# Window attention with an MLP on one core: first scores moved into Q's projection, T1 moved ahead of the turned maxima, and the spread of the sums made to wait for the reads of positions

## The chip, the core and the metric

The kernel runs on one core of a Trainium2 chip. The metric is the device time of one execution in microseconds (us). The core's engines run side by side and meet at semaphores: TensorE (PE; its weight loads stand as PEld), VectorE (DVE), ScalarE (ACT), GpSimd (POOL) and SyncE (SP). POOL and SP also issue transfers (DMAs), each in the order of its own program: a wait at the head of such a program holds up everything behind it.

## What is computed

The reference is a transformer block on an input x of 8 images of 32 x 32 tokens with 384 channels: a layer norm, attention in windows of 14 x 14 tokens (the image is padded to 42 x 42, so there are 9 windows) with 12 heads of 32 channels, a projection with the residual, and then layer norm, an MLP 384 to 1536 to 384 with an exact gelu, and a second residual. The scores of a window get a relative position term, which is itself a product of the queries:

```
attn  = einsum("bqc,bkc->bqk", q * scale, k)
rel_h = einsum("bhwc,hkc->bhwk", r_q, Rh)      # r_q: the queries as 14 x 14
rel_w = einsum("bhwc,wkc->bhwk", r_q, Rw)
attn  = softmax(attn + rel_h[..., :, None] + rel_w[..., None, :])
out   = einsum("bqk,bkc->bqc", attn, v)
```

All arithmetic is in 32 bits. Matmul operands are split into a high part and a small rest, so that a product takes three matmuls.

## The kernel before, in words

Stage 1 is norm and attention, stage 2 the projection and the MLP. Only stage 1 is changed. It goes through 8 images of three **groups** of four heads, 24 groups in all (numbered 0 to 23 here; the first, middle and third group of an image). A group has two **slots** of two heads. While a group's attention is computed, everything for the next group is made between its pieces: one group's first half (`first`) holds the projections of the next group's Q, K and V (`qkv`, 9 matmuls of 512 columns for each half of the tokens: q0, q1, v0, v1, k0, k1) and its products of queries and position table (`positions`: T0 to T4).

The order on every engine is written out by hand. On PE a group runs: q0, q1, scores of pair 0 of the first slot, T0, scores of pair 1, T4, then v0 and v1 with the scores of pairs 2 to 5, the maxima of the slot turned (`turn_max`, called M), T1, T2, T3, the scores of the second slot with k0 and k1 between them, and then the softmax and the values of both slots (`columns`, `values`). In the fourth, fifth and sixth piece of the first slot's softmax come the three transposes R0, R1, R2 (`turn_rel`, L282), in which the position terms of the next group are turned; the V tiles of the next group are turned in the second slot, and in the middle group the next image as well (`turn_x`).

All of q0 to v1, T0 to T4, M, R0 to R2 and the turned tiles use one pair of PSUM banks, `pa`, in strict alternation. The lists `BEFORE_MAX` and `AFTER_MAX` say in which order: a use may begin when the use two places before it has been read out (L-numbers of the profile: Q and K by ACT L490 and then DVE L685, V by ACT L496, T0 to T3 by ACT L504, T4 by L507, M by L515, R by DVE L695 and L697). The scores alternate between two banks of `ps`, each freed by a reduction on DVE (`maxima`, L714). DVE takes the reductions and the read-outs in one written order, too: q0, q1, the first slot's reductions, the second slot's, K, in the middle group of all images but the last the norm of the next image (`normalise`, L640), the turned positions (`rel_out`, L695 and L697), the division of the finished group's output by its sums (`divide`, L725), the V tiles.

The position terms take a way through DRAM: the T read-outs (ACT) are written out by SP in two halves (`windows_out`, L182; the first half behind T1, the second behind T3), read back at a slant by SP in three reads (`windows_in`, L191 twice and L194, semaphore s_rr), and a rest goes the same way on POOL (L790, L204). R0 waits for both. From R2's read-out SP copies the turned positions into the operand of the scores (`place_rel`, L901, `Xs<-RT`), behind the store of the finished group's output (L917, which waits for `divide`) and the copies of Q (L890). The first scores of the next group wait for these copies.

The sums of the finished group go SP to DRAM (L912), and POOL reads them back spread over 128 partitions (`spread`, L798, `R<-sums`, 512 KB); `divide` waits for this. On POOL the spread stands behind the rest's reads, and behind the spread stand, in the middle group, the two instructions that make the next image's reciprocal deviation (`rstd`, L783 and L785, for which `normalise` waits), and then the copies of K (L823).

Of the kernel before, what the change touches and what calls it, by code (L numbers as in the profile page):

```python
# [40 lines left out]
FAR = -(2.0 ** 100)  # L41


BEFORE_MAX = ["q0", "q1", "T0", "T4", "v0", "v1"]
AFTER_MAX = ["T1", "T2", "T3", "k0", "k1"]
QK = ("q0", "q1", "k0", "k1")
V_USES, R_USES = ([f"{x}{k}" for k in range(3)] for x in "VR")
LN_USES = [f"L{k}" for k in range(9)]
# [79 lines left out]
def stage1(nc, ctx, dram, t):  # L128
# [8 lines left out]
    s_tw, s_twp, s_rr, s_rrp = (sem(k) for k in ("t_windows_stored", "t_rest_stored", "rel_windows_read", "rel_rest_read"))  # L137
# [72 lines left out]
    def _(pe):  # L210
# [31 lines left out]
        def qkv(i, g, n, name, uses, between=None):  # L242

            if name[0] == "q":
                pe.wait_ge(s_ht, 9 * i + (6, 9)[int(name[1])])
            for k in range(KB):
                qkv_part(i, g, n, name, uses, k)
                if between:
                    between(k)
# [128 lines left out]
        def first(i, g, last, uses):  # L378


            n = 2 * g
            ni, ng = next_group(i, g)
            more = g < G - 1 or not last
            if more:
                D = 3 * ni + ng
                qkv(ni, ng, n, "q0", uses)
                qkv(ni, ng, n, "q1", uses)
                scores(i, n, range(1))
                positions(D, 0, n, uses)
                scores(i, n, range(1, 2))  # L390
                positions(D, 4, n, uses)
                qkv(ni, ng, n, "v0", uses, lambda k: scores(i, n, range(2 + k, 3 + k)))
                qkv(ni, ng, n, "v1", uses, lambda k: scores(i, n, range(5, 6)) if k == 0 else None)
                turn_max(i, n, uses)
                for k in (1, 2, 3):
                    positions(D, k, n, uses)
                scores(i, n + 1, range(1))
                qkv(ni, ng, n, "k0", uses, lambda k: scores(i, n + 1, range(1 + k, 2 + k)))
                for k in range(2):
                    qkv_part(ni, ng, n, "k1", uses, k)  # L400
                    scores(i, n + 1, range(4 + k, 5 + k))
            else:
                scores(i, n, range(6))
                turn_max(i, n, uses)
                scores(i, n + 1, range(6))

            for s in range(NU // 2):
                columns(i, n, 2 * s)
                columns(i, n, 2 * s + 1)
                if s > 0:  # L410
                    values(i, n, s - 1)
                elif more:
                    qkv_part(ni, ng, n, "k1", uses, 2)
                if s == 0:
                    turn_max(i, n + 1, uses)
                if more and s >= 3:
                    turn_rel(ni, ng, s - 3, n + 1, uses)
# [201 lines left out]
    def _(dve):  # L619
# [107 lines left out]
        def group(i, g, first, last, uses):  # L727
            n = 2 * g
            ni, ng = next_group(i, g)
            pi, pg = (i, g - 1) if g else (i - 1, G - 1)  # L730
            more = g < G - 1 or not last
            norm = g == 1 and not last
            if more:
                q_k_lo(ni, ng, n, "q0", uses)
                q_k_lo(ni, ng, n, "q1", uses)
            maxima(i, n, range(0, 6))
            if g or not first:
                reciprocals(pi, pg)
            maxima(i, n + 1, range(0, 5))
            if more:  # L740
                q_k_lo(ni, ng, n, "k0", uses)
            maxima(i, n + 1, range(5, 6))
            if more:
                q_k_lo(ni, ng, n, "k1", uses)
            if norm:
                normalise(i + 1)
            if more:
                rel_out(ni, ng, n + 1, uses)
            if g or not first:
                divide(pi, pg)  # L750
            if more:
                v_tiles(ni, ng, n + 1, uses)
                if norm:
                    split_h(i + 1, uses)
            if g == 0 and not last:
                statistics(i + 1)
# [22 lines left out]
    @block.gpsimd  # L779
    def _(pool):  # L780
        def rstd(i):
            pool.wait_ge(s_var, i + 1)
            pool.tensor_tensor(t["VE"][:, :], t["MV"][:, :, 1], t["eps"][:, :], ALU.add).then_inc(s_eps, 1)  # L783
            pool.wait_ge(s_eps, i + 1)
            pool.tensor_tensor(t["RS"][:, :], t["VE"][:, :], t["minus_half"][:, :], ALU.pow).then_inc(s_rstd, 1)  # L785

        def rest_out(i, g, t4):

            waits(pool, (s_pf[t4[0]], t4[1] + 1))
            pool.dma_start(td[g, 0, 0:NR, :], TSR[0:NR, 0, :]).then_inc(s_twp, 16)  # L790
            pool.dma_start(td[g, 1, 0:NC, :], TSR[0:NC, 1, :]).then_inc(s_twp, 16)

        def spread(i, g):

            D = 3 * i + g
            waits(pool, (s_rd, 16 * (D + 1)), (s_mul, D))
            flat = rd[g].rearrange("h n -> (h n)")
            pool.dma_start(R[:, :], bass.AP(tensor=flat.tensor, offset=flat.offset,  # L798
                                            ap=[[TOK, 4], [0, 32], [1, TOK]])).then_inc(s_r, 16)

        def place_values(i, n):

            g, pp, N = n // 2, n % 2, 6 * i + n

            waits(pool, (s_pve, 3 * (N + 1)), (s_aos, 16 * (3 * i + g)), (s_rec, 3 * i + g))
            a = AOraw[:]
            pitch = a.ap[0][0]
            half = pp * TOK
            for e in range(2):
                at = 64 * pp + HD * e  # L810
                pool.dma_start(AOn[at:at + HD, :], AOraw[64 * e:64 * e + HD, pp, :]).then_inc(s_ao, 16)
            pool.dma_start(Dn[64 * pp:64 * pp + 64, :],
                         bass.AP(tensor=a.tensor, offset=HD * pitch + half, ap=[[64 * pitch, 2], [32, 32], [1, 32]])).then_inc(s_ao, 16)

        def place_k(i, n, ready):


            z = n % 2
            waits(pool, *ready, (s_st, 12 * (6 * i + n - 1)))
            for e in range(2):  # L820
                head = K[HD * (2 * z + e):HD * (2 * z + e) + HD].bitcast(F32)
                twice = bass.AP(tensor=head.tensor, offset=head.offset, ap=[head.ap[0], [0, 2], [1, TOK]])
                pool.dma_start(Ks[0:2 * HD, 0, z, e, :].bitcast(F32), twice).then_inc(s_k[z], 16)  # L823
                pool.dma_start(Ks[0:2 * HD:2, 1, z, e, :].bitcast(F32), head[:, 1, :]).then_inc(s_k[z], 16)

        def load_x(i):

            for j in range(NT):
                for p0, m, src in window(x, i, j):
                    pool.dma_start(X[p0:p0 + m, j, :], src).then_inc(s_x, 16)  # L830

        def group(i, g, first, last, uses):
            n = 2 * g
            ni, ng = next_group(i, g)
            pi, pg = (i, g - 1) if g else (i - 1, G - 1)
            more = g < G - 1 or not last
            place_k(i, n + 1, ())
            if g or not first:
                place_values(pi, 2 * pg + 1)
            if g == 0 and not last:  # L840
                load_x(i + 1)
            if more:
                rest_out(ni, ng, uses(n, "T4"))
            use = uses(n, "M")
            waits(pool, (s_pf[use[0]], use[1] + 1))
            max_rows(pool, n)
            if more:
                waits(pool, (s_twp, 32 * (3 * ni + ng + 1)))
                rest_in(pool, ng)
            if g or not first:  # L850
                spread(pi, pg)
            if g == 1 and not last:
                rstd(i + 1)
            if more:
                k1 = uses(n, "k1")
                place_k(ni, 2 * ng, ((s_pf[k1[0]], k1[1] + 1),))
            place_values(i, n)

        def image(i, first, last):
            uses = Uses(i, last)  # L860
            for g in range(G):
                group(i, g, first, last, uses)

        rstd(0)
        rest_out(0, 0, Prologue()(4, "T4"))
        pool.wait_ge(s_twp, 32)
        rest_in(pool, 0)
        k1 = Prologue()(4, "k1")
        place_k(0, 0, ((s_pf[k1[0]], k1[1] + 1),))
        image(0, True, False)  # L870
        for i in range(1, B - 1):
            image(i, False, False)
        image(B - 1, False, True)
        place_values(B - 1, NP - 1)
        spread(B - 1, G - 1)
# [608 lines left out]
```

## Time and profile before

| | |
|---|---|
| median of 3 runs | 2270.99 us (2264.22 to 2281.66) |
| the profiled execution | 2274.24 us, span 2272.3 us |
| stage 1 / stage 2, by the first scores and the last values | about 85 to 1275 us / behind it |
| PE busy | 2067.4 us (91%), 13536 matmuls |
| DVE, ACT, POOL busy | 1135.3 (50%), 753.3 (33%), 619.5 us (27%) |
| mean granted TensorE clock | 0.963 of full |

The profile gives for each engine what it did and when, and for idle time ahead of an instruction what ended it (`<-`). "issue" there means that no releaser was found in the records; ahead of L282 it stands for the reads of positions, whose landing the profile does not tie to its wait. The granted clock is a share of 2.4 GHz; it has the levels 0.5 (1.2 GHz) and 1.0, and a stretch shows the mean. Lines such as L302 are those of the kernel above; one group lasts from its first scores (L302) to the next group's.

### The profile page before, as it was taken

To read this page: it belongs to the slowest core of one execution; us is meant where nothing else is said; L and a number is where in the kernel's file an instruction comes from. 1 tells how busy PE (TensorE), PEld (TensorE's weight loads), DVE (VectorE), ACT (ScalarE), POOL (GpSimd) and SP (SyncE) were. 2 spreads that over 40 slices of the span, in tenths; PEclk is the share of its full clock that TensorE was granted. 3 is DMA by queue.
4 is the path that set the end of the run, shared out by engine and by line. 5 is a ranking of instruction groups with operands and counts; after the bars stand their busy time and mean duration, and the time that the engine had idled before them with its cause. 6 is when DMAs were issued, how large, how long until landed. Compare 5 with 4: busy or idle time off the path is not lost. (4 is left out here: it accounts for less than half of the span.)

```text
span 2272.3 us, 35343 instructions
## 1 busy us (share of the span) xinstructions
PE 2067.4 (91%) x13536; PEld 1738.8 (77%) x13536; DVE 1135.3 (50%) x2326; ACT 753.3 (33%) x1637; POOL 619.5 (27%) x965
## 2 busy tenths in 40 slices
PE   3799889989999999988998559999999999999999
PEld 2577667767777777767776449999999999999998
DVE  5364454554554645635544255545555555555553
ACT  4244435444454544443543221111111111111111
POOL 1433433434334343443333121111111111111110
PEclk9899989989999999998998669999999999999999
DMA  2665655756657666575565251111111111111000
GB/s 82 129 129 128 146 124 129 161 115 140 145 129 158 153 144 153 130 156 115 126 156 124 66 181 42 42 42 42 42 39 34 36 38 36 38 42 42 28 28 28
DMA packets 150988, 216.80 MB, mean 95 GB/s; under 512 B 79544, under 2 KB 110756, under 8 KB 150857
## 3 DMA queue, kind: packets, MB, share of 16 engines
q1 hardware_dynamic: 100728, 132.69, 22.0%
q0 software_dynamic: 50128, 82.34, 17.3%
q8 instruction: 84, 1.38, 0.2%
q14 instruction: 48, 0.39, 0.1%
HBM read 69.64 MB, written 46.79 MB: 51 GB/s over the span
## 5 line engine op out<-in xcount | busy, mean ns | idle before, releaser
L1167 PE MATMUL pY<-W,Hd 128*128 128x384 f32 x2304 | 408.7, 335 | 0.0
L1167 PEld LDWEIGHTS pY<-W,Hd 128*128 128x128 f32 x2304 | 399.9, 188 | 1.2
L1154 PE MATMUL pH<-h2T,W 128*128 128x512 f32 x1728 | 396.8, 391 | 3.7 <-DVE h2T L1259 3.7
L1154 PEld LDWEIGHTS pH<-h2T,W 128*128 128x128 f32 x1728 | 325.5, 189 | 71.2 <-issue 4.1
L237 PE MATMUL pa<-hT,Wqkv 128*128 128x512 f32 x1296 | 360.2, 406 | 2.1 <-DVE hT L654 1.6
L714 DVE TENSOR_REDUCE Mx<-ps 98x2 f32<-98x392 f32 (+2 forms) x576 | 277.1, 522 | 155.5 <-PE ps L302 126.5
L237 PEld LDWEIGHTS pa<-hT,Wqkv 128*128 128x128 f32 x1296 | 226.2, 192 | 41.7 <-issue 5.4
L1203 ACT ACTIVATE GH<-pH,lb 128x512 f32<-128x512 f32 x192 | 132.2, 689 | 374.5 <-PE pH L1154 368.0
L346 PE MATMUL pt<-Xs,Ks 128*98 128x196 f32 (+2 forms) x1920 | 245.8, 273 | 1.3 <-DMA Xs<-M 1.3
L346 PEld LDWEIGHTS pt<-Xs,Ks 128*98 128x98 f32 (+2 forms) x1920 | 209.8, 176 | 32.0 <-ACT P L532 17.1
L532 ACT ACTIVATE P<-pt 98x392 f32<-98x392 f32 x384 | 169.7, 491 | 165.8 <-PE pt L346 164.2
L372 PE MATMUL po<-P,V 98*33 98x196 f32 (+2 forms) x1920 | 199.3, 330 | 0.0
L302 PE MATMUL ps<-Ks,Xs 127*98 127x196 f32 x768 | 130.3, 273 | 52.4 <-DMA Xs<-RT 24.5
L302 PEld LDWEIGHTS ps<-Ks,Xs 127*98 127x98 f32 x768 | 97.7, 169 | 97.8 <-DVE Mx L714 62.5
L1267 DVE CAST Hd<-GH 128x512 fp32r<-128x512 f32 x192 | 102.5, 534 | 138.6 <-ACT GH L1203 138.6
L1305 POOL TENSOR_TENSOR X<-X,pb 128x384 f32<-128x384 f32 x64 | 80.2, 1284 | 315.4 <-DMA X<-in_x 291.7
L1196 ACT ACTIVATE GH<-pX,n2b,n2w 128x512 f32<-128x512 f32 x48 | 35.8, 776 | 367.7 <-PE pX L1145 356.6
L1269 DVE TENSOR_TENSOR Hd<-GH,Hd 128x512 fp32r<-128x512 f32 x192 | 152.5, 794 | 6.6
L1133 PE MATMUL pX<-Wp,A 128*128 128x384 f32 x576 | 107.7, 346 | 34.2 <-DMA lb<-in_lin_b 30.5
L1133 PEld LDWEIGHTS pX<-Wp,A 128*128 128x128 f32 x576 | 104.8, 196 | 34.8 <-DMA lb<-in_lin_b 30.7
L372 PEld LDWEIGHTS po<-P,V 98*33 98x33 f32 (+2 forms) x1920 | 92.9, 112 | 45.8 <-ACT P L532 1.2
L823 POOL DMA_DIRECT2D Ks<-K x96 | 54.0, 562 | 262.0 <-PE pt L346 209.9
(123 smaller groups left out, 2430.0 us busy)
## 6 DMA issues: line engine op xcount, KB each, us to landing
Xs<-Q SPq DMA_DIRECT2D x96, 256.0 KB, 6.4
Ks<-K POOLq DMA_DIRECT2D x96, 256.0 KB, 5.0
Xs<-RT SPq DMA_DIRECT2D x96, 224.0 KB
positions_windows<-TS SPq DMA_DIRECT2D x96, 165.4 KB
Ks<-K POOLq DMA_DIRECT2D x96, 128.0 KB, 6.3
AOn<-AOraw POOLq DMA_DIRECT2D x96, 128.0 KB, 6.3
R<-sums POOLq DMA_DIRECT2D x24, 512.0 KB, 8.7
heads_out<-AOn SPq DMA_DIRECT2D x24, 512.0 KB, 5.8
```

What stands on the lines that cost most here:

```text
L237: mm = pe.matmul(bank[:, :], Wqkv[:, a, k, col], hT[:, b, k, tok], start=(k == 0 and (a, b) == (0, 0)), stop=(k == KB - 1 and a == 1))
L302: mm = pe.matmul(ps[0:HALF, e, 196 * d:196 * d + 196], Qe[:, AT[2 * w + d]:AT[2 * w + d] + HALF], Ke[:, 196 * w:196 * w + 196], start=True ...
L346: mm = pe.matmul(bank[0:rows, at:at + nq], lhs, Xs[:, z, e, q0:q0 + nq], start=a == 0, stop=a == 1)
L372: mm = pe.matmul(bank[64 * e:64 * e + HD + 1, at:at + nq], vals(e), p[0:rows, p0:p0 + nq], start=k == 0 and kind != "own", stop=k == len(p ...
L532: act.activation(p[0:HALF, 0:392], bank[0:HALF, 0:392], ACT.Exp).then_inc(s_exp, 1)
L714: dve.tensor_reduce(dst, src, AX.X, ALU.max).then_inc(s_red, 1)
L1133: mm = pe.matmul(bank[:, 0:DIM], A[:, a, k, 128 * j:128 * j + 128], Wp[:, b, k, :], start=(k == 0 and (a, b) == (0, 0)), stop=(k == G - 1 ...
L1154: mm = pe.matmul(pH[:, m % 2], W1[:, a, k, 128 * m:128 * m + 128], hT[:, b, k], start=(k == 0 and (a, b) == (0, 0)), stop=(k == KB - 1 and ...
L1167: mm = pe.matmul(pY[:, j, 0:DIM], Hd[:, a, m, 128 * j:128 * j + 128], W2[:, b, m], start=(m == 0 and (a, b) == (0, 0)), stop=(m == FB - 1 ...
L1203: act.activation(GF[:, m % 2, :], pH[:, m % 2], ACT.Gelu, bias=t["lb1"][:, m:m + 1]).then_inc(s_gelu, 1)
L1267: dve.tensor_copy(Hd[:, 0, m], GF[:, m % 2]).then_inc(s_gh, 1)
L1269: dve.tensor_tensor(Hd[:, 1, m], GF[:, m % 2], Hd[:, 0, m].bitcast(F32), ALU.subtract).then_inc(s_gl, 1)
```

## The change

Three things are changed. The scores of pair 0 of the first slot move from behind q1 to a place between q1's second and last third, and DVE reduces them between the read-outs of q0 and q1. T1 moves from behind the turned maxima M to the place in front, and the alternation of `pa` with it, on PE and ACT. The spread of the sums on POOL waits for the three reads of positions of the same group as well. No instruction is added or dropped.

```
-BEFORE_MAX = ["q0", "q1", "T0", "T4", "v0", "v1"]
-AFTER_MAX = ["T1", "T2", "T3", "k0", "k1"]
+BEFORE_MAX = ["q0", "q1", "T0", "T4", "v0", "v1", "T1"]
+AFTER_MAX = ["T2", "T3", "k0", "k1"]
...
                 qkv(ni, ng, n, "q0", uses)
-                qkv(ni, ng, n, "q1", uses)
-                scores(i, n, range(1))
+                qkv(ni, ng, n, "q1", uses, lambda k: scores(i, n, range(1)) if k == 1 else None)
...
+                positions(D, 1, n, uses)
                 turn_max(i, n, uses)
-                for k in (1, 2, 3):
+                for k in (2, 3):
                     positions(D, k, n, uses)
...
                 q_k_lo(ni, ng, n, "q0", uses)
+            maxima(i, n, range(0, 1))
+            if more:
                 q_k_lo(ni, ng, n, "q1", uses)
-            maxima(i, n, range(0, 6))
+            maxima(i, n, range(1, 6))
...
-        def spread(i, g):
+        def spread(i, g, *reads):
             D = 3 * i + g
-            waits(pool, (s_rd, 16 * (D + 1)), (s_mul, D))
+            waits(pool, (s_rd, 16 * (D + 1)), (s_mul, D), *reads)
...
-                spread(pi, pg)
+                spread(pi, pg, *([(s_rr, 48 * (3 * ni + ng + 1))] if more else []))
```

On PE, at the start of a group, L237 is the projection, L302 the scores of a pair, L259 a T:

```order
 L372 MATMUL po<-P,V 33x128 x2
-L237 MATMUL pa<-hT,Wqkv 128x512 x18
-L302 MATMUL ps<-Ks,Xs 98x196 x4
+L237 MATMUL pa<-hT,Wqkv 128x512 x15
+L302 MATMUL ps<-Ks,Xs 98x196 x4
+L237 MATMUL pa<-hT,Wqkv 128x512 x3
 L259 MATMUL pa<-RB,Q 98x216 x6
 L302 MATMUL ps<-Ks,Xs 98x196 x4
```

The four score matmuls moved ahead of the last three of q1's projection; T0 now stands directly behind q1.

On PE behind the end of V's projection, L317 is the turned maxima M, and 6 rows of L259 are one T:

```order
 L237 MATMUL pa<-hT,Wqkv 128x512 x6
-L317 MATMUL pa<-ident,Mx 20x128
-L259 MATMUL pa<-RB,Q 98x216 x18
+L259 MATMUL pa<-RB,Q 98x216 x6
+L317 MATMUL pa<-ident,Mx 20x128
+L259 MATMUL pa<-RB,Q 98x216 x12
 L302 MATMUL ps<-Ks,Xs 98x196 x4
```

T1 moved ahead of M; it takes the bank of v0 instead of v1's, M takes v1's, and T2 takes T1's.

On POOL, in a middle group, the rows before, with the semaphores that each waits for (recip_stored is the sums' store, variance and var_eps belong to the next image's norm):

```order
L204 DMA TS<-positions_rest 112x1x56
L798 DMA R<-sums 128x1x1024 [waits normalised,recip_stored]
L783 TENSOR_TENSOR VE<-MV,eps 128x10 [waits variance]
L785 TENSOR_TENSOR RS<-VE,minus_half 128x10 [waits var_eps]
L823 DMA Ks<-K 64x1x1024 [waits score_columns,pa0_evacuated]
```

And of the change:

```order
L204 DMA TS<-positions_rest 112x1x56
L800 DMA R<-sums 128x1x1024 [waits rel_windows_read,normalised,recip_stored]
L785 TENSOR_TENSOR VE<-MV,eps 128x10 [waits variance]
L787 TENSOR_TENSOR RS<-VE,minus_half 128x10 [waits var_eps]
L825 DMA Ks<-K 64x1x1024 [waits score_columns,pa0_evacuated]
```

Nothing moved here, but the spread waits for one semaphore more (rel_windows_read is s_rr, the three reads on SP), and the rows behind it wait with it.

## Rows read from the trace of the kernel before

**Rows 1.** PE's waits in stage 1: waiter, releaser, us in total, times, longest.

```profile
PE pa L282 <- issue: 30.8, 7, 8.0
PE ps L302 <- DMA Xs<-RT: 24.5, 7, 11.7
```

**Rows 2.** Stretches: length, busy us (instructions) by engine, PE clock, DMA share, GB/s.

```profile
895.61:946.13 50.52, 47.77 (x386) 37.31 (x385) 31.83 (x72) 26.35 (x63) 18.41 (x31) 1.00 0.59 136
946.13:992.53 46.40, 44.50 (x355) 34.80 (x354) 20.89 (x45) 21.70 (x54) 17.00 (x31) 1.00 0.60 136
...
507.22:555.33 48.11, 44.48 (x355) 34.73 (x354) 20.77 (x44) 21.69 (x54) 17.35 (x31) 1.00 0.56 129
992.53:1052.70 60.17, 50.21 (x356) 38.95 (x354) 26.23 (x65) 22.04 (x54) 22.28 (x40) 0.86 0.64 137
...
sum 387.13, PE 341.03 PEld 264.80 DVE 178.36 ACT 160.88 POOL 130.07; mean PE 48.72 PEld 37.83 DVE 25.48 ACT 22.98 POOL 18.58
```

**Rows 3.** Timeline at the start of group 17: start, us, engine, line, [idle before <-releaser].

```profile
945.49 0.75 DVE L685 SCALAR_TENSOR_TENSOR Q<-pa,qkvb,Q 128x512 fp32r<-128x512 f32 x1 [2.39 <-ACT Q L490]
...
946.13 0.54 PE L302 MATMUL ps<-Ks,Xs 127*98 127x196 f32 x4
946.50 0.76 PE L259 MATMUL pa<-RB,Q 128*98 128x216 f32 x6
...
947.71 2.12 DVE L714 TENSOR_REDUCE Mx<-ps 98x2 f32<-98x392 f32 x4
...
948.33 0.90 PE L302 MATMUL ps<-Ks,Xs 127*98 127x196 f32 x4 [1.06 <-DVE Mx L714]
949.07 0.81 PE L259 MATMUL pa<-RB,Q 128*112 128x216 f32 x6
```

**Rows 4.** Timeline of group 17 behind the turned maxima: T1 to T3 and their read-outs.

```profile
956.77 2.29 PE L259 MATMUL pa<-RB,Q 128*98 128x216 f32 x18 [0.67 <-ACT VT L496]
...
957.65 1.12 ACT L504 COPY TS<-pa 98x432 f32<-98x432 f32 x2 [0.78 <-PE pa L259]
```

**Rows 5.** Timeline: last read of positions, spread and R0, groups 17 and 18.

```profile
967.24 0.45 SPq L194 DMA_DIRECT2D TS<-positions_windows  x1
967.62 0.68 POOL L798 DMA_DIRECT2D R<-sums  x1 [3.81 <-DMA sums<-Dr]
...
1015.35 0.68 POOL L798 DMA_DIRECT2D R<-sums  x1
1016.09 0.46 SPq L194 DMA_DIRECT2D TS<-positions_windows  x1
...
1026.41 0.88 PE L282 MATMUL pa<-ident,TS 98*112 98x98 f32 x4 [8.03 <-issue]
```

**Rows 6.** Stretches of 1 us behind the reads of group 13, a middle one.

```profile
771.20:772.20 1.00, 1.00 (x10) 0.85 (x12) 0.00 (x0) 0.44 (x2) 1.00 (x1) 1.00 0.98 172
772.20:773.20 1.00, 1.00 (x12) 0.63 (x9) 0.00 (x1) 0.44 (x2) 0.96 (x1) 1.00 0.28 74
```

**Rows 7.** Timeline of group 13: spread, norm, R0's read-out, R2.

```profile
770.19 0.68 POOL L798 DMA_DIRECT2D R<-sums  x1 [3.76 <-DMA sums<-Dr]
...
773.20 3.99 DVE L640 TENSOR_SCALAR X<-X,MV,RS 98x384 f32<-98x384 f32 x10 [2.13 <-POOL RS L785]
...
777.70 0.57 DVE L697 TENSOR_TENSOR RT<-pa,RT 112x392 fp32r<-112x392 f32 x1
...
778.89 0.42 PE L282 MATMUL pa<-ident,TS 112*112 112x112 f32 x2
```

**Rows 8.** Timeline of group 17's end: division, copies of positions, next group's first scores.

```profile
977.53 1.22 DVE L725 TENSOR_TENSOR AOn<-AOn,R 128x1024 f32<-128x1024 f32 x1
...
983.02 2.52 SPq L901 DMA_DIRECT2D Xs<-RT  x2
...
992.53 0.52 PE L302 MATMUL ps<-Ks,Xs 127*98 127x196 f32 x4
```

**Rows 9.** The spread's tile R: time from issue to landing, all 24.

```profile
DMA to landing us min/median/max: 7.6/8.7/10.5
```

## The prediction, made before the changed kernel ran

> **What bounds the kernel now.** I read the busy shares first: PE is at 91% of the span, and in stage 1 it is in nearly every group the engine whose order sets the end. So the change is worth what it takes from PE's waits. The list of PE's waits in stage 1 has four large entries. The two long ones are [rows 1]: R0 (L282) waits 30.8 us in seven groups, and the first scores of a slot wait 24.5 us in seven places for the copied positions, 11.7 of it once, at the start. The two others are short and recur in each group: 1.06 us ahead of the scores of pair 1, ended by a reduction [rows 3], and 0.67 us ahead of T1, ended by V's read-out [rows 4].
>
> Then I cut stage 1 into groups. A third group without a long wait takes 46.40 us, a middle one, with the next image's norm, 50.52 [rows 2]. The seven groups in which R0 waits (2, 3, 4, 7, 8, 18, 22) take 387.13 us together [rows 2]. Two of them are middle groups with a norm, the other five go by 46.40: 2 x 50.52 + 5 x 46.40 = 333.04. So 54.1 us are lost there, more than the waits' 30.8. The rest is the clock: group 18 is 13.77 us over 46.40, with a wait of 8.03 [rows 5] and a mean granted clock of 0.86, while group 8, 1.71 us over, kept 1.00 [rows 2]. A long wait is followed by a stretch at 1.2 GHz.
>
> What makes R0 wait is the timeline of POOL and SP. In group 17 the spread is issued 0.38 us behind the last read of positions, and R0 does not wait; in group 18 it is issued 0.74 us ahead of it, and R0 starts 10.3 us behind the read's issue, after 8.03 us of waiting [rows 5]. In six of the seven the spread is ahead of that read, in the other 0.07 us behind it. The spread takes 7.6 to 10.5 us to land [rows 9], and the small reads get through only between its packets.
>
> **The change, part by part.** The sum is made against the profiled execution, 2274.24 us (span 2272.3), which lies 3.25 us above the median of the runs.
>
> *Scores into q1.* Before, the pair's scores run at 946.13 for 0.37 us, T0 follows at 946.50 for 0.73 by the spacing of its matmuls, and the scores of pair 1 wait until 948.33, since DVE first reads out q1 and then begins to reduce at 947.71; T4 starts at 949.07 [rows 3]. After, q1's last third (0.71 us) stands behind the scores: scores at 945.42, q1's end at 946.50. DVE has q0 read out at 946.24 [rows 3], reduces from there, 0.56 us each and half a microsecond apart, until 947.28. The scores of pair 1 start behind T0, at 947.23, without the wait. But T4 needs q1's bank: ACT ends q1 at 947.39 (0.2 us after PE, 0.69 long), DVE's read-out runs 0.75 us [rows 3] to 948.18, T4 starts at 948.23. That is 0.84 us earlier, with a new wait of 0.6 in place of 1.06. 23 groups have this: **-19.3 us**.
>
> *T1 in front of M.* V's projection ended 0.67 + 0.27 us ahead of T1's 956.77 [rows 4], at 955.83. T1 now starts there, on v0's bank, which is long free, and takes 0.71. M then waits for v1's read-out, some 0.2 us. T2 needs T1's bank, which ACT frees about 0.2 + 0.52 us after T1's end (its copies take 0.52 to 0.56 each [rows 4]), at 957.35. Before, T2 began at 957.48. So the wait only moves, and **-0.13 x 23 = -3.0 us** is left. T1's read-out and the first half of the stores come 0.9 us earlier, M and the maxima's copies on POOL 0.7 later; these have 3 us and more to spare except while the next image loads.
>
> *Spread after the reads.* The seven waits at R0 with their slow clock go: **-54 us**. The price lies behind the spread. (1) In the seven middle groups with a norm, POOL makes the reciprocal deviation behind the spread. In group 13 the spread is issued at 770.19, the norm starts at 773.20, R0's read-out behind it ends at 778.27, and R2, which needs R0's bank, runs at 778.89 without a wait [rows 7]. So R2 can start 8.1 us after the spread's issue. The traffic shows the reads' end: 172 GB/s until 772.20, then 74, the spread's own pace [rows 6]. With 0.3 us for the wake-up the spread is issued at 772.6, R2 may run at 780.7: a new wait of 1.8 us. The least is none, if the reads end 2 us earlier; the most 4, if they end only when R0 itself starts, 4.4 us ahead of R2. I add 1 us for the clock, between none (group 8) and the 5.7 of group 18. 7 x 2.8 = **+19.6 us**. (2) `divide` waits for the spread. In group 17 the reads would be in by 970.0 and the spread lands 8.7 us after an issue at 970.3 [rows 9], at 979.0, where the division began at 977.53 [rows 8]. The division, the store behind it on SP and the copies of positions are late by 1.5 us (0.4 to 3.3 by the fastest and slowest spread), and the next first scores come 0.84 us earlier. The copies are issued until 985.54 and the scores start at 992.53 unhindered [rows 8], so the slack is under 7 us; I take 3, since some such places wait already [rows 1]. That just holds in third groups. In first groups, where the next image's load delays the reads, I put +7 us for six of them, and +4 us for the second slot's first scores, which come up to 0.97 us earlier to copies that land no earlier. **+11 us**.
>
> The Trainium skill (DMA: Bandwidth & Descriptors, Anatomy of one DMA — SWDGE (gpsimd) path) prices such a transfer at about 2 us plus its bytes over 436 GB/s, an estimate of 3.2 us for 512 KB; with that the division would never be late, 7 us of the last term would go, and the sum would be 2221.5. The rows say 7.6 to 10.5 [rows 9], so the sum goes by them.
>
> Sum: -19.3 - 3.0 - 54 + 19.6 + 11 = -45.7, so **2228 us**, 1.9% under the median.
>
> **The rivals.** *Each new wait brings the clock down.* The seven waits at R2 are 1.8 us by my count, near the 1.71 us that group 8 lost at full clock [rows 2] and far from the 8.03 of group 18 [rows 5]. If each is followed by a slow stretch worth the 5.7 us of group 18 and not 1, the sum is 7 x 4.7 = 33 us worse: 2261. For it: the waits come every third group. Against it: group 8. The Trainium skill (TensorE: Matmul & The Clock Gate, HAM oscillation — how this bites in real kernels) has this as a rule: a PE that waits for data once in each round of a loop is throttled again each round, and loses more than the waits. By that rule the time is this rival's. Chance 0.13.
>
> *The reads come in sooner.* The first half of the stores goes out 0.9 us earlier and nothing competes with the reads. If they land 0.8 us earlier, R2 waits 1.0 us at full clock (+7 instead of 19.6) and the copies of positions cost 5 instead of 11: 2210. Chance 0.17.
>
> *The spread is not what delays the reads.* Then the seven waits stay, and the added waits come on top: -22 + 20 + 11 = +9, 2283, within 1%. The two timelines [rows 5] speak against it. Chance 0.04.
>
> *Slower: the division becomes the bound.* The spread now runs beside the copies of K and the store. If it lands 12 us after its issue, `divide` and with it SP's copies are 5 us late, and the first scores of the 16 other groups wait some 3 us and lose 1 to 2 more at a low clock: 16 x 4.5 = 72 us, 2300. It decides from about 10 us of landing, where the slack of 3 us is used up. The slowest of the 24 took 10.5, and that one beside the reads [rows 9]. Chance 0.04.
>
> **How the numbers follow.** The forecast has 0.62; its own range is 2212 to 2246 from the bounds of R2's wait (0 to 4 us, seven times) and of the copies. About 1%, 23 us, is what a measurement of this kernel tells from no change. The range of 8 in 10 takes in the sooner reads and the clock rival: 2204 to 2262. Faster by over 1% is below 2248: the forecast and the sooner reads, 0.79, and a little of the clock rival, 0.80; within 1%, most of the clock rival, the reads' rival and the forecast's edge, 0.16; slower 0.04.
>
> **What would show it.** At the scores of pair 1 the wait on L714 goes, and T4 waits some 0.6 us on DVE's read-out of Q. T1 has no wait, T2 one on ACT's read-out of T1. R0's waits fall below 5 us in total. In seven middle groups R2 waits on DVE's read-out of R0, and DVE's norm waits 4 to 5 us on POOL. A clean third group takes 45.4 us, a middle one about 51. Wrong would be: R0 still waiting with the spread behind the reads; a granted clock under 0.95 in middle groups; or first scores that wait for the copied positions in third groups.

## The result and the profile after

The changed kernel takes 2252.06 us (median of 20 runs, 2242.27 to 2267.56), the kernel before 2271.59 us in the same sitting. The ratio is 0.9948, with a 95% interval from 0.9927 to 0.9969: half a per cent faster. This ratio, and those of the experiments, leave out runs over 1.5% above the fastest of their kernel, which only the kernel before has, so they lie somewhat above the quotients of the medians. The gain is 12 us by the ratio and 20 us by the medians, where the forecast had 46. The time lies inside the wide range (2204 to 2262), but outside the forecast's own (2212 to 2246), and the case that came, a change within 1%, had been given 0.16. The profiled execution took 2253.67 us (span 2251.6), 20.6 us less than that of before; the sum said 45.7. So 25 us of the expected gain are missing, and the experiments look for those.

PE's waits from 85 to 1275 us, most of stage 1 (waiter, releaser, us in total, times, longest), stand beside [rows 1]:

```profile
PE ps L302 <- DMA Xs<-RT: 35.3, 13, 5.2
PE pa L282 <- DVE RT L697: 13.9, 6, 3.0
PE pa L259 <- DVE Q L685: 12.7, 21, 0.6
PE pa L269 <- DVE V L668: 5.4, 3, 3.5
PE ps L302 <- DVE Mx L714: 1.2, 4, 0.5
```

R0's wait for the reads, 30.8 us before, is gone. R2 (L282 on DVE's read-out) waits as foretold, 13.9 us in six places of the seven. The first scores of a slot wait 35.3 us in 13 places for the copied positions, against 24.5 in seven before. The 24.5 hold 11.7 us ahead of the first scores of all, at 87 us; the changed kernel's wait there, 7.4 us, ends at 84.5 us and so lies outside the stretch. Apart from the start it is 35.3 us against 12.8. (The lists of the experiments hold the start, 8.1 to 12.6 us, except those of e6 and e7.) The turned tiles of V wait 5.4 us, which the prediction did not have at all.

The start of group 17, beside [rows 3], has the order that was foretold: the scores of pair 1 follow T0 without a wait and T4 waits 0.57 us for Q's read-out. T1 (L259 at 949.35) has no wait any more [rows 4]; M and T2 have one of 0.17 and 0.16 us.

```profile
939.69 0.53 PE L302 MATMUL ps<-Ks,Xs 127*98 127x196 f32 x4
...
941.36 0.56 PE L302 MATMUL ps<-Ks,Xs 127*98 127x196 f32 x4
942.50 0.89 PE L259 MATMUL pa<-RB,Q 128*112 128x216 f32 x6 [0.57 <-DVE Q L685]
...
949.35 0.77 PE L259 MATMUL pa<-RB,Q 128*98 128x216 f32 x6
950.30 0.28 PE L317 MATMUL pa<-ident,Mx 128*20 128x128 f32 x1 [0.17 <-ACT VT L496]
950.73 0.64 PE L259 MATMUL pa<-RB,Q 128*98 128x216 f32 x4 [0.16 <-ACT TS L504]
```

Cut into groups from first scores to first scores, as in [rows 2], a third group without a long wait takes 45.18 us, 1.22 less than before (the prediction: 0.97). The rows below are that group and the sums over the seven middle groups (1, 4, ... 19), the six first (3, 6, ... 18) and the seven third ones (2, 5, ... 20), in that order, and then the same three sums for the kernel before.

```profile
342.26:387.44 45.18, 44.11 (x355) 34.74 (x354) 20.74 (x45) 21.63 (x54) 16.92 (x31) 1.00 0.60 137
...
sum 373.24, PE 345.70 PEld 270.92 DVE 221.33 ACT 184.88 POOL 136.31; mean PE 49.39 PEld 38.70 DVE 31.62 ACT 26.41 POOL 19.47
...
sum 303.97, PE 273.67 PEld 215.56 DVE 157.32 ACT 129.74 POOL 131.74; mean PE 45.61 PEld 35.93 DVE 26.22 ACT 21.62 POOL 21.96
...
sum 327.02, PE 313.43 PEld 245.63 DVE 146.17 ACT 151.68 POOL 117.77; mean PE 44.77 PEld 35.09 DVE 20.88 ACT 21.67 POOL 16.82
```

```profile
sum 373.20, PE 345.96 PEld 269.69 DVE 223.97 ACT 183.84 POOL 130.00; mean PE 49.42 PEld 38.53 DVE 32.00 ACT 26.26 POOL 18.57
...
sum 311.07, PE 277.25 PEld 215.32 DVE 157.53 ACT 131.35 POOL 132.48; mean PE 46.21 PEld 35.89 DVE 26.25 ACT 21.89 POOL 22.08
...
sum 331.21, PE 314.39 PEld 245.49 DVE 145.55 ACT 152.04 POOL 118.31; mean PE 44.91 PEld 35.07 DVE 20.79 ACT 21.72 POOL 16.90
```

With the prediction's terms (the waits at R0 with their clock off, 0.97 off each group, R2's 19.6 on the middle groups, the copies' 11 on the first) they should take 364.8, 294.4 and 318.0. They are 8.4, 9.6 and 9.0 us over. The shortfall is spread over all three kinds of group, and each has its own wait.

**Middle groups** wait at R2. In group 16 the spread goes out at 910.39, the norm's reciprocal deviation stands behind it, DVE waits 5.82 us for that, reads R0 out late, and R2 starts 8.13 us behind the spread's issue:

```profile
910.39 0.68 POOL L800 DMA_DIRECT2D R<-sums  x1 [6.51 <-DMA TS<-positions_windows]
...
913.40 3.98 DVE L640 TENSOR_SCALAR X<-X,MV,RS 98x384 f32<-98x384 f32 x10 [5.82 <-POOL RS L787]
...
918.52 0.42 PE L282 MATMUL pa<-ident,TS 112*112 112x112 f32 x2 [3.04 <-DVE RT L697]
```

Two stretches behind that wait show what follows it: 3.4 us at a granted clock of 0.50, which is 1.2 GHz, and then full clock again. Over two of the seven middle groups, 1 and 4, the mean granted clock is 0.88 and 0.94, which is one of the signs of being wrong that the prediction had named.

```profile
919.64:923.03 3.39, 3.39 (x23) 2.50 (x24) 1.75 (x3) 2.00 (x6) 0.00 (x0) 0.50 0.62 174
923.10:926.50 3.40, 3.40 (x34) 2.60 (x30) 1.58 (x6) 1.37 (x3) 0.95 (x2) 1.00 0.96 189
```

**First groups** wait ahead of the second slot's first scores: 5.2, 4.9, 2.0, 2.4, 3.8 and 4.4 us, 22.7 together. In group 18 the copies of positions for that slot are issued from 981.33, POOL issues the next image's load right behind, and the scores wait until 1001.81:

```profile
981.33 5.44 SPq L903 DMA_DIRECT2D Xs<-RT  x2
...
984.51 7.18 POOL L832 DMA_DIRECT2D X<-in_x  x12
...
1001.81 0.95 PE L302 MATMUL ps<-Ks,Xs 127*98 127x196 f32 x4 [4.41 <-DMA Xs<-RT]
```

**Third groups** lose in two places where the spread is slow, groups 8 and 20. It takes up to 12.2 us to land, against 10.5 before [rows 9]. In group 20 the division waits for it, V's read-out stands behind the division on DVE, and PE waits for V:

```profile
DMA to landing us min/median/max: 7.6/8.4/12.2
...
1123.98 1.23 DVE L725 TENSOR_TENSOR AOn<-AOn,R 128x1024 f32<-128x1024 f32 x1 [6.12 <-DMA R<-sums]
...
1125.92 0.68 PE L269 MATMUL pa<-ident,VT 128*112 128x128 f32 x2 [3.45 <-DVE V L668]
```

### The profile page after: what moved, and what is told of

Same layout as the page of the kernel before. It is cut to its first block and busy times, and to the rows that moved or that the text cites. A ratio compares the mean times of both kernels' runs of the same rounds, so it can differ in the third digit from the quotient of the medians.

```text
span 2251.6 us, 35344 instructions
## 1 busy us (share of the span) xinstructions
PE 2060.2 (91%) x13536; PEld 1738.9 (77%) x13536; DVE 1134.7 (50%) x2326; ACT 751.9 (33%) x1637; POOL 624.3 (28%) x965
## 5 line engine op out<-in xcount | busy, mean ns | idle before, releaser
L237 PE MATMUL pa<-hT,Wqkv 128*128 128x512 f32 x1296 | 369.7, 411 | 2.1 <-DVE hT L654 1.6
L714 DVE TENSOR_REDUCE Mx<-ps 98x2 f32<-98x392 f32 (+2 forms) x576 | 276.6, 521 | 163.8 <-PE ps L302 135.7
L237 PEld LDWEIGHTS pa<-hT,Wqkv 128*128 128x128 f32 x1296 | 228.2, 195 | 40.1 <-issue 5.4
L302 PE MATMUL ps<-Ks,Xs 127*98 127x196 f32 x768 | 126.6, 275 | 47.0 <-DMA Xs<-RT 42.7
L302 PEld LDWEIGHTS ps<-Ks,Xs 127*98 127x98 f32 x768 | 100.2, 175 | 85.9 <-issue 47.9
L204 POOL DMA_DIRECT2D TS<-positions_rest x192 | 111.4, 604 | 57.3 <-DMA positions_rest<-TS 55.0
```

What stands on the lines that cost most here:

```text
L204: pool.dma_start(dst, src).then_inc(s_rrp, 16)
L237: mm = pe.matmul(bank[:, :], Wqkv[:, a, k, col], hT[:, b, k, tok], start=(k == 0 and (a, b) == (0, 0)), stop=(k == KB - 1 and a == 1))
L302: mm = pe.matmul(ps[0:HALF, e, 196 * d:196 * d + 196], Qe[:, AT[2 * w + d]:AT[2 * w + d] + HALF], Ke[:, 196 * w:196 * w + 196], start=True ...
L714: dve.tensor_reduce(dst, src, AX.X, ALU.max).then_inc(s_red, 1)
```

## The experiments

All were timed beside the kernel before (medians 2270.65 to 2272.29 us), so medians of different sittings are compared directly. "Wait" is the spread's wait for the reads.

| | what | median us | ratio to before, 95% |
|---|---|---|---|
| e1 | before, wait | 2282.1 | 1.0053 [1.0019, 1.0086] |
| e8 | before, wait, scores | 2282.19 | 1.007 [1.004, 1.0099] |
| e9 | before, wait, T1 | 2263.01 | 0.9981 [0.9949, 1.0013] |
| | the change: wait, scores, T1 | 2252.06 | 0.9948 [0.9927, 0.9969] |
| e2 | scores, T1, no wait | 2316.35 | 1.022 [1.0171, 1.0268] |
| e3 | change, norm first | 2239.88 | 0.9884 [0.9839, 0.993] |
| e4 | change, spread in four | 2260.14 | 0.9967 [0.9937, 0.9997] |
| e5 | change, norm first and spread in four | 2215.16 | 0.9776 [0.9731, 0.982] |
| e6 | change, image load late | 2276.99 | 1.0061 [1.0028, 1.0094] |
| e7 | e5, image load late | 2210.14 | 0.9761 [0.9713, 0.9808] |
| e10 | e5, image load in six pairs | 2250.52 | 0.993 [0.9902, 0.9958] |
| e11 | before, wait, norm first, spread in four | 2227.84 | 0.9814 [0.9767, 0.9861] |
| e12 | e11 and T1 | 2216.65 | 0.9769 [0.9722, 0.9816] |
| e13 | e5, image load in four triples | 2196.98 | 0.9689 [0.9654, 0.9724] |
| e14 | e5, image load in pairs and triples | 2200.47 | 0.9711 [0.9673, 0.9748] |

### The wait alone, and the moves alone

e1 is the kernel before with the change's edit of `spread` and its call, and nothing else. e2 is the changed kernel with

```
-                spread(pi, pg, *([(s_rr, 48 * (3 * ni + ng + 1))] if more else []))
+                spread(pi, pg)
```

> The kernel before with the third part of the change alone: the spread waits for the reads of positions, scores and T1 stay where they were. Theory A (the later spread takes R0's waits away, and gives back through what stands behind it: the norm, and the division with the copies behind it): R0 waits under 5 us in all, R2 waits 1.5 to 3 us in six or seven middle groups, the first scores wait for copied positions 25 us or more, about 2255. Theory B (the copies' waits come from the scores being asked for earlier, not from the spread): first scores wait about as before, 24 us with the one at the start, so before minus 54 plus some 24 for the norm, about 2240.

> The changed kernel with the spread as it was: scores and T1 moved, no wait for the reads. Theory A: no wait at R2, no wait at the turned V, first scores wait about as before; clean groups 1.2 us shorter each, 27 us in all. R0's waits are open: the reads go out about 0.9 us earlier, so the spread may fall behind them by itself; with R0's waits as before 2245, without them 2195 to 2215. Theory B: the first scores wait 35 us as in the changed kernel, 2230 or more even without R0's waits.

PE's waits in the same stretch, e1 and then e2:

```profile
PE ps L302 <- DMA Xs<-RT: 40.5, 13, 12.6
PE ps L302 <- DVE Mx L714: 21.3, 25, 1.1
PE pa L282 <- DVE RT L697: 20.9, 7, 4.3
PE pa L269 <- DVE V L668: 6.0, 4, 2.7
```

```profile
PE pa L282 <- issue: 58.5, 15, 4.6
```

The wait takes R0's stalls away in e1 too, so the spread was what delayed the reads [rows 5]. But it brings 20.9 us at R2, 6.0 at V and more at the copies (27.8 against 12.8, both apart from the start), and the kernel gets slower, 2282 us where the two theories had 2255 and 2240: the edit on which 54 of the 76 us of foretold gain rested does not pay by itself. The second slot's first scores of first groups wait 2.2 to 3.2 us in e1 as well, though no scores were moved: 16.7 us in all six, against 5.0 in three of them before and 22.7 in the changed kernel. So most of them do not come from earlier scores, as the prediction had argued for its 4 us, but from copies that land late.

Without the wait, e2, R0 waits in 15 groups and not in seven, 58.5 us. The moves send the sums out earlier, so the spread is now issued ahead of the last read in 15 groups, and these are the 15 in which R0 waits. The moves alone cost 2%, where theory A of e2 had 2195 to 2245 us (theory B's 2230 or more holds, but through R0's waits, which it had left out); with the wait they gain 30 us. Neither half of the change has a price of its own.

### The moves, one at a time

e8 is e1 with the scores' edit on PE and DVE, e9 is e1 with T1's edit in the lists and in the order of PE.

> The kernel before with the wait for the reads and the scores' move, T1 left where it was. By the rows' prices (0.84 us a group for the scores, 0.13 for T1) a clean third group comes to 45.4 us (46.4 before, 45.24 with both moves) and the whole to about 2255 us. The rival, that T1's move carries the gain (the turned maxima are what PE waited for): third groups stay at 46.0 to 46.3 and the time near the 2282 of the wait alone.

> The kernel before with the wait for the reads and T1's move, the scores left where they were. Theory T (T1's move carries the gain: its windows leave sooner, so the reads of positions, the spread behind them and all that waits for it come sooner): PE's waits ahead of T1 (15.4 us in 23 places) go, R2 waits some 14 to 16 us in place of 20.9, and the time is about 2255 to 2262 us. Theory F (either move alone is given back as waits for the copies, the division and R2, and only both together with less to wait for pay): the time stays within 0.4% of the 2282 us that the wait alone and the wait with the scores' move took.

Waits of e8, then of e9:

```profile
PE pa L282 <- DVE RT L696: 20.8, 7, 4.0
PE pa L259 <- ACT VT L495: 15.4, 23, 0.7
PE pa L269 <- DVE V L667: 13.0, 8, 3.8
```

```profile
PE pa L282 <- DVE RT L698: 15.7, 7, 3.5
```

My expectation for e8 missed: without T1's move the scores' move gains nothing over e1, though a clean third group does come down, from 46.4 to 45.6 us. The move takes away the 21.3 us that e1 waits ahead of pair 1 (L714) for 13.3 new ones at T4, T1's 15.4 stay, and V waits 13.0 us in place of 6.0: PE comes to the division's and the copies' places sooner, and they are no sooner ready. T1's move without the scores' gains 19 us, as theory T said (2263.0 us for its 2255 to 2262), and lowers R2's wait from 20.9 to 15.7. Group 17 shows why: from M to the spread, that is to the landing of the reads it waits for, it is 14.75 us in e1 and 12.80 in the changed kernel.

```profile
968.30 0.27 PE L317 MATMUL pa<-ident,Mx 128*20 128x128 f32 x1
...
983.05 0.68 POOL L798 DMA_DIRECT2D R<-sums  x1 [6.77 <-DMA TS<-positions_windows]
```

```profile
963.10 0.69 POOL L800 DMA_DIRECT2D R<-sums  x1 [5.26 <-DMA TS<-positions_windows]
```

M itself is 0.95 us later in the order (it starts so far behind T1), so the reads, and with them the spread, the division and the copies, come about a microsecond sooner. With T1 moved, the scores' move is worth some 11 us (e9 to the changed kernel), so what it gains hangs on what else is late.

### The norm first, and the spread in four

e3 changes POOL's order, e4 the spread's shape; e5 has both.

```
+            if g == 1 and not last:
+                rstd(i + 1)
             if g or not first:
                 spread(...)
-            if g == 1 and not last:
-                rstd(i + 1)
```
```
-            pool.dma_start(R[:, :], bass.AP(..., ap=[[TOK, 4], [0, 32], [1, TOK]])).then_inc(s_r, 16)
+            for h in range(4):
+                pool.dma_start(R[32 * h:32 * h + 32, :], bass.AP(..., offset + TOK * h, ap=[[0, 32], [1, TOK]])).then_inc(s_r, 16)
```

> The changed kernel with the two instructions of the next image's norm on POOL ahead of the spread instead of behind it. Theory A: R2's waits (13.9 us in six groups) go, and the stretches at 1.2 GHz behind them; middle groups near 49.5 us instead of 53.9, so 25 to 30 us less, about 2225. The other waits stay. If the waits at R2 only move to the next first scores, 2245 to 2252.

> The changed kernel with the spread as four transfers, one per head to 32 partitions each, instead of one with a slowest dimension of 4. Theory A: it lands in 4 to 5 us instead of 8.7 (the traffic of 70 to 80 GB/s goes up), the division no longer waits for it, the waits at the turned V go and the first scores' waits fall from 35 to 25 us or less; R2's waits stay or grow by 1.5 us each for the three more issues on POOL: about 2240. Theory B: the first scores' waits stay at 35 us, 2252 or more.

> The changed kernel with the spread in four transfers and the norm of the next image ahead of it on POOL. Theory A (what the change lost lies in three separate waits: the norm behind the spread, the division behind a spread of 8 to 12 us, the copies of positions): the waits for R2 (13.9 us after the change, 24.5 with four transfers alone) and for V go to about zero, clean middle groups come to 49 us, third groups to 45.2, and only the copies' waits (35 to 45 us) stay; about 2232 us, against 2240 with the norm first alone. Theory B (there is one floor, the copies of positions, and what is taken from another wait comes back there): the copies' waits grow to 55 us or more and the time is no better than the 2240 of the norm first alone.

Rows in the order e3 (two), e4 (two, and the spread's landing), e5 (one, and the sums over its seven middle and six first groups):

```profile
PE ps L302 <- DMA Xs<-RT: 46.1, 15, 8.6
PE pa L269 <- DVE V L668: 10.7, 4, 3.5
```

```profile
PE ps L302 <- DMA Xs<-RT: 39.2, 14, 8.7
PE pa L282 <- DVE RT L697: 24.5, 7, 4.9
...
DMA to landing us min/median/max: 2.5/2.9/4.7
```

```profile
PE ps L302 <- DMA Xs<-RT: 42.1, 14, 9.2
...
sum 346.99, PE 334.24 PEld 262.99 DVE 222.18 ACT 183.67 POOL 145.37; mean PE 47.75 PEld 37.57 DVE 31.74 ACT 26.24 POOL 20.77
sum 312.19, PE 275.72 PEld 216.57 DVE 158.47 ACT 129.54 POOL 144.29; mean PE 45.95 PEld 36.10 DVE 26.41 ACT 21.59 POOL 24.05
```

With the norm first R2 no longer waits, and 12 us are gained; some comes back, most of it as waits for V (10.7 us after 5.4) and a little at the copies (37.5 us after 35.3, both apart from the start), so that not all middle groups reached the length I expected. With the spread in four pieces each piece lands in a median of 2.9 us, and all four, issued half a microsecond apart, in some 4.5 us from the first issue, where the whole took 8.4. V's waits go, the copies' fall a little (30.5 us after 35.3, both apart from the start), but four issues on POOL ahead of the norm make R2 wait 24.5 us, and no time is gained. Together each edit covers the other's weak place: R2 and V do not wait, the seven middle groups take 346.99 us in place of 373.24, and the time is 2215 us, better than the 2232 expected. What stays are the copies in first groups, 312.19 us, 8 more than in the changed kernel. Theory A of e5 holds.

### The next image's load

e6 and e7 issue the load behind the spread of first groups. e10, e13 and e14 cut its 12 transfers up, the first of them in the third group before (X is free by then): six pairs at three places of each of the two groups; three triples there and one at the old place; three pairs there and two triples.

```
-            if g == 0 and not last:
-                load_x(i + 1)
             if more:
                 rest_out(...)
...
             if g or not first:
                 spread(...)
+            if g == 0 and not last:
+                load_x(i + 1)          # e6, e7
+            some_x(i, g, 1)            # e10, e13, e14: this place, the old one and the group's end
```

> The changed kernel with the load of the next image (POOL, in first groups) moved behind the spread, nothing else. Theory A (the copies for slot two come late in first groups since the next image's load is ahead of them on the DMA engines): the waits of the second slot's first scores in first groups, 18.9 us more than predicted, fall to 5 us or less in all, first groups come from 45.4 to 52.5 us down to 45 to 48, and the time to about 2235 us. Theory B (they are late since SP issues them late, behind the reads and the store): the waits stay near 3 to 5 us each, and the time is within 0.3% of the changed kernel's 2252.

> The changed kernel with all three: spread in four, norm ahead of it, load of the next image behind it. Theory A (three separate waits, each with its own remedy): the gains add up, about 2215 us, with waits on PE of at most 25 us left in all between 85 and 2140 us. Theory B (one floor): about 2235 us, the copies' waits 40 us or more.

> Spread in four and norm first, and the next image's load cut into six pairs of pieces, three of them in the third group before and three in the first group, none of them more than 1.2 us of POOL's issue at a time. Theory A (it is the load's 7 us of back-to-back issue that delays whichever copies stand behind it): first groups come to 45 to 47 us as with the late load, middle groups to 49 to 50 as with the load in its old place, and the time to about 2185 us. Theory B (the DMA engines have no room left in any group, so the copies are late wherever the load is put): third groups lose their clean 45.2 us, waits for the copies stay at 30 us or more, and the time is 2205 us or more.

> Spread in four, norm first, and the next image's load in four triples of pieces: three in the third group before, one at the load's old place in the first group. Theory A (the load delays copies only by standing in one block ahead of them): VectorE no longer waits for the load, PE's waits for Q fall from 59.6 us back to about 12.7, middle groups to 49.3 to 50, first groups stay at 45.2 to 47.5, third groups lose under 1 us each, and the time is about 2190 us. Theory B (no room in any group): third groups or first groups wait 2 us and more for the copies, and the time is 2205 us or more.

> As the last one, with three pairs of pieces in the third group and two triples in the first, the last one behind the spread. Theory A: as the last one, about 2190 us, if the last triple lands ahead of the statistics; if it doesn't, VectorE waits some 3 to 8 us for it in first groups and the time lies between 2190 and 2250 us. Theory B: 2205 us or more with waits for the copies, not for Q.

Rows in the order e6 (two), e10 (PE's waits, DVE's wait for the load), e13 (one, and the sums over the seven middle and six first groups):

```profile
PE ps L302 <- DMA Xs<-RT: 45.2, 10, 7.1
PE pa L269 <- DVE V L668: 17.2, 7, 4.7
```

```profile
PE pa L259 <- DVE Q L685: 59.6, 21, 9.1
PE ps L302 <- DMA Xs<-RT: 26.2, 11, 11.7
...
DVE ST L628 <- DMA X<-in_x: 73.5, 6, 12.7
```

```profile
PE ps L302 <- DMA Xs<-RT: 26.8, 10, 8.2
...
sum 345.45, PE 332.40 PEld 261.45 DVE 223.90 ACT 183.56 POOL 151.07; mean PE 47.49 PEld 37.35 DVE 31.99 ACT 26.22 POOL 21.58
sum 275.70, PE 267.88 PEld 210.54 DVE 156.33 ACT 129.63 POOL 118.40; mean PE 44.65 PEld 35.09 DVE 26.06 ACT 21.60 POOL 19.73
```

In e6 all six waits of the second slot in first groups are gone, so in the changed kernel they come from the load beside these copies. But the time is 2277 us, not the 2235 of theory A, and not the 2252 of theory B either: the load now stands ahead of the copies for the next group, whose first scores wait 4.8 to 7.1 us in six middle groups, and V waits 17.2 us, most of it in first groups, where the spread now meets the load. e7, with the spread in four, has no waits at V, but up to 7.8 us at the start of five middle groups, and is no better than e5 within the intervals. Its time is near theory A's 2215, but not by its mechanism, as the copies' waits are 38.8 us and not under 25. e10 has a time like theory B's, but not for its reason: waits for the copies are down to 26.2 us, and the last pieces land so late that DVE's statistics of the next image wait for them, 73.5 us, with Q's read-out behind them, 59.6 us on PE. So its time decided nothing, though its first groups came to 45.2 to 46.5 us, as theory A said. With the last pieces earlier, e13 and e14, first groups take 275.70 us in place of 303.97 and of e5's 312.19, middle groups 345.45, all seven within 0.1 us of each other, and the time is 2197 us. That is 3.1% under the kernel before and the best kernel here. Part of the gain is paid back in third groups, which now hold pieces of the load and take 328.0 us where e5 has 316.6. Of e13's 26.8 us of waits for copies, 8.1 are the start and 8.2 one place ahead of group 6, where the copies land late in e13 and e14 alike; why stays open.

### The moves once nothing else is late

e11 is e1 with the norm first and the spread in four, e12 adds T1's move; e5 is the third of the series.

> The kernel before with the wait for the reads, the spread in four and the norm first, but neither the scores' nor T1's move. If the moves keep their price once nothing else is late (1.18 us in each of 23 groups, as the clean third groups show): about 2215 + 27 = 2242 us. If the moves only shift waiting: within 0.4% of 2215 us.

> As the last one, with T1's move and without the scores' move. If the scores' move is worth its 0.84 us a group once the reads, the division and the norm no longer wait: about 2215 + 19 = 2234 us, with clean third groups of 46.1 us. If it is T1's move that carried the change: within 0.4% of 2215 us.

Group 17 in e11, e12 and e5:

```profile
921.55:967.93 46.38, 44.45 (x355) 34.73 (x354) 20.88 (x45) 21.72 (x54) 18.38 (x34) 1.00 0.61 134
```

```profile
916.86:962.84 45.98, 44.42 (x356) 34.86 (x355) 20.88 (x45) 21.72 (x54) 18.25 (x34) 1.00 0.61 137
```

```profile
919.23:964.49 45.26, 44.23 (x355) 34.82 (x354) 21.07 (x45) 21.59 (x54) 17.52 (x33) 1.00 0.62 139
```

A clean third group pays 0.40 us for T1 and 0.72 for the scores. Over 23 groups that is 9 and 17 us. The medians give 11.2 and 1.5: T1's gain arrives whole, the scores' is given back. The sums say where: with the scores' move third groups fall from 321.8 to 316.6 us, but first groups rise from 303.5 to 312.2. PE comes earlier to copies that come no earlier, as in e8. So e12 met its rival (T1's move carries the change), and e11's 2228 us lies between its two cases. 2242 and 2234 us were too high, since I took e5's 2215 as the place where nothing was late, and its first groups still were.

## Why the prediction missed

*Scores into q1, −19.3 us.* The order, the new wait at T4 (0.57 us for 0.6) and the size in a clean group (0.72 for 0.84) came as worked out. What failed is the assumption that a gain in each group's own length adds up: where the next place on the path is a copy's landing, it does not. In the whole the move was worth 0 us (e1 to e8), some 11 (e9 to the change) and 1.5 (e12 to e5), by what else was late.

*T1 in front of M, −3.0 us.* The mechanism (T1 and T2 without a long wait, the stores 0.9 us sooner) was right, the size was not: 0.40 us in a clean group and not 0.13, and 11, 19 and 30 us in the whole by three pairs of runs (e11 to e12, e1 to e9, e8 to the change). I valued the earlier stores only as a rival, while through them the reads, and the spread that now waits for the reads, come about a microsecond sooner in each group.

*The waits at R0, −54 us.* They all went; the rows on the spread's place [rows 5] were read rightly.

*R2 behind the norm, +19.6 us.* The waits are 13.9 us, against 7 x 1.8 = 12.6. The clock behind them was put at 1.0 us each. The trace has stretches at 1.2 GHz of 27 us in all at five of the six, which cost up to half of that, 14 us and not 7. With the waits that is up to 28 us for a term of 19.6, and the difference is as large as the 8.4 us that middle groups are over.

*Division and copies, +11 us.* This is the step that failed, in its path and in its size. The sum let a late division reach PE only through SP's copies, at the next group's first scores, with 7 us for the first groups and nothing for the third ones. There PE waits little: 1.9, 1.5 and 0.5 us in groups 1 to 21, although in these groups the division waits for the spread 12 times, 22.3 us in all. PE is reached at two other places. The first is V's read-out, which stands behind the division on DVE and was not in the sum: PE waits 1.8 us in group 8 and 3.5 in group 20, with 10.2 us at 1.2 GHz, up to 10.4 us together, where the seven third groups are 10.8 us over 7 x 45.18; with the spread in four these waits go (e4). The second is the first scores of the second slot in first groups, priced at +4: 22.7 us in six waits, with 20.5 us at 1.2 GHz, up to 32.9 us together, as much as the six first groups are over 6 x 45.18. Before, it was 5.0 us in three waits. That they come where the next image's load runs beside the copies is shown by e6 and e13; why the wait for the reads alone raises them to 16.7 us (e1), with the load in its old place, is not shown. The fourth rival had named a spread of over 10 us, and 12.2 us was met, but through V and not through the copies.

*The clock.* Between 130 and 1180 us PE had 15 waits of 1.6 us or more. With 13 of them goes a stretch at 1.2 GHz that begins between 2.1 us ahead of their end and 1.2 us behind it, 61 us in all, so up to 31 us of cost; with two, of 1.96 and 1.99 us, none. Group 8 of before with its 1.71 us at full clock [rows 2] was not enough to go by: group 2 in the same trace, with a wait of 1.65 us at R0, has a mean granted clock of 0.93. The rival "each new wait brings the clock down" was half right: nearly every wait did, but in nine of the 13 cases for 3.4 us and so for some 2 us, not for the 5.7 of group 18. The Trainium skill (TensorE: Matmul & The Clock Gate, HAM oscillation — how this bites in real kernels) tells of a matmul kernel that waits some 3 to 5 us for data in each round of its loop and is throttled in each. These are longer waits than the 1.8 us of the rival, so the page spoke for it less than the prediction made of it; in the changed kernel's trace all nine waits above 2 us have such a stretch, and four of the six below.

*The spread's landing.* Why the estimate of 3.2 us did not hold for the whole transfer, while its quarters take 2.9 us each, another section of the page that I had quoted makes plain. The spread's access pattern has 4 as its slowest dimension; in pieces it has 32. The Trainium skill (DMA: Bandwidth & Descriptors, Rules for kernel authors) says that the slowest dimension decides how many of the 16 DMA engines work on a transfer, and that a leading one below 16 confines it to as many at most. The trace agrees: 0.28 of the DMA engines busy while it ran alone [rows 6], near 4 of 16, and 8.4 us against 2.9. Read ahead of the prediction, that rule would have told what could be done about the bound.

## What to carry to other kernels

When an edit makes PE's own part of a round shorter, ask of each round whether PE or a chain of transfers reaches the round's end last; a gain on PE counts only where it is PE, and an edit that starts the chain sooner (T1 here) may be worth several times what its own rows say: 3 us by the prediction, 11 to 30 measured. A wait that is put on a queue to protect one transfer makes everything behind it late, so move the unrelated work (the norm) ahead of it and shorten what waits (the spread) in the same edit: each of the two alone gained 12 us or nothing, both together 37. Cut a bulk load into pieces and place them where the small transfers have slack, but not so late that its own reader waits.

## What the runs showed of the hardware

A transfer of 512 KB to 128 partitions from a pattern whose slowest dimension is 4 took 7.6 to 12.2 us; as four transfers of 32 partitions, the same bytes took 2.5 to 4.7 us each, and some 4.5 us from the first issue to the last landing. Of the 15 waits of PE named above, which took 1.6 to 5.2 us, 13 came with a stretch of 3.4 to 10.2 us at a granted clock of 0.50: 61 us in all, which cost up to 31 us beside 40 us of waits.
